# Row norms of a small language model tower: application moved from VectorE to ScalarE and GpSimd

### What does this kernel compute?

```python
def _layernorm(x, axis=-1, eps=1e-05):
    m = jnp.mean(x, axis=axis, keepdims=True)
    v = jnp.var(x, axis=axis, keepdims=True)
    return (x - m) / jnp.sqrt(v + eps)

h = tok(x, ...)                                   # embedding, attention, MLP
h = h + attn(_layernorm(h), W_qkv, W_proj)        # causal, 12 heads of 16
h = h + ffn(_layernorm(h), ...)                   # router, experts, attention
# ffn itself starts with (x - mu) * rsqrt(var + 1e-6) * gamma1 + beta1
```

### What was edited?

For each row norm GpSimd now makes two more values behind the power: mean times rstd, and then that product times -1, the offset `shift`. ScalarE computes x * rstd + shift with one Identity activation for each half. VectorE keeps the statistics only. ScalarE's token and causal pipelines become one stage longer; their last steps (`tok_end`, `causal_end`) run later in its program. The scratch of GpSimd's indirect DMA is set to 8192.

```diff
-        half_neg = sb("half_neg", [P, 3])
+        half_neg = sb("half_neg", [P, 5])
+        shift, shift3, shift4 = two("shift", [P, HALVES]), two("shift3", [P, HALVES]), two("shift4", [P, HALVES])
...
# GpSimd
+            def row_power(RSTD, SHIFT, RV, have, freed, sig_out, n):
+
+                power(RSTD[:], RV[:, :, 1], 0, have, freed, sig_out, n)
+                pool.wait_ge(sig_out.sem, sig_out.done(n, 1))
+                nc.gpsimd.tensor_tensor(SHIFT[:], RV[:, :, 0], RSTD[:], ALU.mult).then_inc(sig_out.sem, 1)
+                pool.wait_ge(sig_out.sem, sig_out.done(n, 2))
+                nc.gpsimd.tensor_tensor(SHIFT[:], SHIFT[:], half_neg[:, 3:5], ALU.mult).then_inc(sig_out.sem, 1)
...
-                    power(rstd3[s][:], rv3[s][:, :, 1], s, S["ve3"], S["x3"], S["rs3"], n)
+                    row_power(rstd3[s], shift3[s], rv3[s], S["ve3"], S["x3"], S["rs3"], n)
...
# ScalarE
+            def row_apply(src, dst, RSTD, SHIFT, rs_, out_sig, freed, n):
+
+                act.wait_ge(rs_.sem, rs_.done(n))
+                for f in freed:
+                    act.wait_ge(f.sem, f.freed(n))
+                for h in range(HALVES):
+                    i = nc.scalar.activation(dst(h), src(h), ACT.Identity, bias=SHIFT[:, h:h + 1], scale=RSTD[:, h:h + 1])
+                i.then_inc(out_sig.sem, 1)
...
# ScalarE, token step: behind the copy of y1T, ahead of the exponentials
+                if norm2:
+                    n, s = norm2
+                    row_apply(tile_of(H, n), tile_of(X, n), rstd[s], shift[s], B_["rs"], B_["x"], [], n)
...
# ScalarE, causal step: behind the exponentials, ahead of raw_heads
+                if last:
+                    n, s = last
+                    row_apply(lambda h: x3[s][:, h], tile_of(X, n), rstd4[s], shift4[s], C_["rs"], C_["x"], [], n)
+                if back:
+                    n, s = back
+                    row_apply(lambda h: h2[s][:, h], lambda h: x3[s][:, h], rstd3[s], shift3[s], S["rs3"], S["x3"], [S["x3T"], C_["x"]], n)
...
-            pipeline(act, causal_step, 4, late={2: second_layer, SEQS + 2: first_layer})()
+            causal_end = pipeline(act, causal_step, 5, late={2: second_layer, 3: tok_end, SEQS + 2: first_layer})
...
             choice_exp(1)
+            causal_end()
...
# VectorE: row_apply and its three calls are gone; row_stats waits earlier
-            def row_apply(src, dst, RV, RSTD, rs_, out_sig, freed, n):
-                dve.wait_ge(rs_.sem, rs_.done(n))
-                for f in freed:
-                    dve.wait_ge(f.sem, f.freed(n))
-                for h in range(HALVES):
-                    i = nc.vector.tensor_scalar(dst(h), src(h), RV[:, h, 0:1], RSTD[:, h:h + 1], ALU.subtract, ALU.mult)
-                i.then_inc(out_sig.sem, 1)
...
-    nc = bacc.Bacc("TRN2", target_bir_lowering=False, num_devices=1)
+    nc = bacc.Bacc("TRN2", target_bir_lowering=False, num_devices=1, dynamic_dma_scratch_size=8192)
```

More of the change, by code:

```diff
@@ L256, in head_signals @@
             names = {
-                "bn": 1, "ag": 1, "ve": 1, "rs": 1, "x": 1, "xh": 1, "xc": 1, "xT": 1, "xTs": 1,
+                "bn": 1, "ag": 1, "ve": 1, "rs": 3, "x": 1, "xh": 1, "xc": 1, "xT": 1, "xTs": 1,
                 "qq": 1, "hq": 1, "qk": 1, "v": 1, "hi": 1, "lo": 1, "vs": 1,
@@ L269, in build @@
         B_ = head_signals("b", len(CAUSAL1), len(CAUSAL2), {
-            "cut": 2, "pj": 1, "h2": 1, "bn3": 1, "ag3": 1, "ve3": 1, "rs3": 1, "x3": 1, "base": 1,
+            "cut": 2, "pj": 1, "h2": 1, "bn3": 1, "ag3": 1, "ve3": 1, "rs3": 3, "x3": 1, "base": 1,
             "x3T": 1, "x3Ts": 1, "lg": 1, "lgs": 1})
@@ L344, in settle, with tile_of, tile @@
             eng.wait_ge(ld_const, 32)
+        def tile_of(T, n):
+            def tile(h):
+                if isinstance(n, int):
+                    return T[:, 2 * n + h, 0:DIM]
+                return T[:, bass.ds(2 * n + h, 1), 0:DIM].rearrange("p a b -> p (a b)")
+            return tile
         def tiles(T, n):
@@ L413, in _ @@
                                         bass.IndirectOffsetOnAxis(ap=idx[:, t:t + 1], axis=0)).then_inc(rows_first if t < 2 * HALVES else rows_in, 16)
-            pool.wait_ge(dve_consts, 6)
+            pool.wait_ge(dve_consts, 7)
             def power(out, var, s, have, freed, sig_out, n):
@@ L458, in tok_step @@
                     S = B_
-                    power(rstd[s][:], rv[s][:, :, 1], s, S["ve"], S["x"], S["rs"], n)
+                    row_power(rstd[s], shift[s], rv[s], S["ve"], S["x"], S["rs"], n)
             tok_end = pipeline(pool, tok_step, 5, late={SEQS: lambda: stage(0, 0), SEQS + 2: lambda: stage(1, 1)})
@@ L469, in causal_step @@
                     n, s = last
-                    power(rstd4[s][:], rv4[s][:, :, 1], s, C_["ve"], C_["x"], C_["rs"], n)
+                    row_power(rstd4[s], shift4[s], rv4[s], C_["ve"], C_["x"], C_["rs"], n)
                 def cut(n, s, k):
@@ L575, in high_halves, with tok_step @@
                     nc.scalar.activation(wqkv[:, k], wqkv_raw[:, k], ACT.Copy, scale=WS).then_inc(weights_hi, 1)
-            def tok_step(new, heads, norm1, mlp):
+            def row_apply(src, dst, RSTD, SHIFT, rs_, out_sig, freed, n):
[5 more added lines that the diff above has]
+                i.then_inc(out_sig.sem, 1)
+            def tok_step(new, heads, norm1, mlp, norm2):
                 if new:
@@ L602, in soon_x @@
                 evac(xT[s][:].rearrange("p a b -> p (a b)"), bank(0).bitcast(F16), S["xT"], used, S["xTs"], n)
-            pipeline(act, tok_step, 4, late={2: high_halves, 3: lambda: folded(2, W12, 7, DIM),
-                                             SEQS + 2: lambda: soon_x(B_, 0, 0, B_["v"])})()
+            tok_end = pipeline(act, tok_step, 5, late={2: high_halves, 3: lambda: folded(2, W12, 7, DIM),
+                                                       SEQS + 2: lambda: soon_x(B_, 0, 0, B_["v"])})
             act.wait_ge(slots_set, 9)
@@ L645, in heads_T, with causal_step @@
                 evac(OT[s][:].rearrange("p a b -> p (a b)"), bank(6)[0:CH, :], S["o2"], used, S["o2s"], n)
-            def causal_step(soon, new, mid, back):
+            def causal_step(soon, new, mid, back, last):
                 S = B_
@@ L745, in _ @@
             nc.vector.memset(half_neg[:, 0:2], -0.5).then_inc(dve_consts, 1)
+            nc.vector.memset(half_neg[:, 3:5], -1.0).then_inc(dve_consts, 1)
             nc.vector.memset(mean_of[:], 1.0 / P).then_inc(dve_consts, 1)
@@ L798, in row_stats @@
                 dve.wait_ge(ag.sem, ag.freed(n))
+                dve.wait_ge(rs_.sem, rs_.freed(n))
                 for h in range(HALVES):
@@ L803, in row_stats @@
                 dve.wait_ge(bn.sem, bn.done(n))
-                dve.wait_ge(rs_.sem, rs_.freed(n))
                 for h in range(HALVES):
@@ L879, in tok_step @@
                     whole_norm_stats(r1[s][:], bs[s], mv[s], a_res, a_bn, a_ag, a_sq, n)
-                if norm2:
-                    n, s = norm2
-                    row_apply(tile_of(H, n), tile_of(X, n), rv[s], rstd[s], S["rs"], S["x"], [], n)
                 if new:
@@ L1020, in causal_step @@
                     row_stats(lambda h: h2[s][:, h], bsr3[s], rv3[s], EPS_ROW, S["bn3"], S["ag3"], S["ve3"], S["rs3"], n)
-                if last:
-                    n, s = last
-                    row_apply(lambda h: x3[s][:, h], tile_of(X, n), rv4[s], rstd4[s], C_["rs"], C_["x"], [], n)
                 if mid and isinstance(mid[0], int) and mid[0] == SEQS - 1:
@@ L1027, in causal_step @@
                     queries(S, *new)
-                if back:
-                    n, s = back
-                    row_apply(lambda h: h2[s][:, h], lambda h: x3[s][:, h], rv3[s], rstd3[s], S["rs3"], S["x3"], [S["x3T"], C_["x"]], n)
                 if new:
@@ L1121, in _ @@
             pe.wait_ge(ld_const, 32)
-            pe.wait_ge(dve_consts, 12)
+            pe.wait_ge(dve_consts, 13)
             pe.wait_ge(slots_set, 9)
@@ L1241, in first_products @@
                 pe.wait_ge(ld_attn, 32)
-                pe.wait_ge(dve_consts, 14)
+                pe.wait_ge(dve_consts, 15)
                 pe.wait_ge(a_ss.sem, a_ss.done(SEQS - 2))
```

### What did one profiled run look like?

The page is one execution under the profiler, slowest core; times in us unless marked ns, Lnnn a source line. Parts: engine busy times, 40 slices in busy tenths (PEclk is TensorE's granted clock), DMA queues, the critical chain, the costliest instruction groups (busy, mean ns, idle before and its releaser), DMA issues. The chain is left out here.

```text
span 550.0 us, 11357 instructions
## 1 busy us (share of the span) xinstructions
PE 437.6 (80%) x4248; PEld 324.2 (59%) x4248; DVE 359.6 (65%) x774; ACT 260.5 (47%) x372; POOL 215.3 (39%) x297
## 2 busy tenths in 40 slices
PE   0798898975465889989988642678899999999985
PEld 0677786865424457556755432454676776767654
DVE  4003588788665678898899688878885564655601
ACT  0012444451207156355535461247859669577580
POOL 3711135465605232563355326604045242521333
PEclk9889899897657799999999875769999999999989
DMA  4901100000000000000000400000000000000000
GB/s 166 358 14 45 72 0 1 0 1 0 1 1 1 1 1 2 2 2 1 0 0 1 151 1 0 1 2 2 1 1 17 15 2 14 14 0 15 1 15 30
DMA packets 6171, 13.13 MB, mean 24 GB/s; under 512 B 914, under 2 KB 5108, under 8 KB 5492
## 3 DMA queue, kind: packets, MB, share of 16 engines
q1 hardware_dynamic: 5364, 11.02, 5.8%
q0 software_dynamic: 768, 1.57, 0.9%
HBM read 11.02 MB, written 1.57 MB: 23 GB/s over the span
## 5 line engine op out<-in xcount | busy, mean ns | idle before, releaser
L929 DVE TENSOR_REDUCE QS<-PS 128x4 f16<-128x1024 f32 (+2 forms) x88 | 99.6, 1176 | 32.5 <-PE PS L1097 31.3
L636 ACT ACTIVATE PT<-PS 128x1024 f32<-128x1024 f32 (+1 forms) x88 | 84.4, 996 | 24.4 <-PE PS L1097 24.4
L1097 PE MATMUL PS<-QT 64*128 64x256 f16 (+1 forms) x768 | 65.0, 269 | 14.7 <-ACT PT L636 6.9
L551 POOL TENSOR_TENSOR fold<-H,fold 128x512 f16<-128x512 f32 x24 | 27.1, 1159 | 84.8 <-ACT H L731 84.8
L1097 PEld LDWEIGHTS PS<-QT 64*128 64x128 f16 x768 | 24.9, 96 | 53.4 <-issue 24.1
L1258 PE MATMUL PS<-ident,QS 128*128 128x128 f16 x576 | 41.1, 230 | 17.5 <-DVE QS L895 16.1
L1097 PE MATMUL PS<-PT,VA 128*32 128x256 f32 (+1 forms) x768 | 50.8, 373 | 2.6 <-POOL PT L478 2.4
L1258 PEld LDWEIGHTS PS<-ident,QS 128*128 128x128 f16 x576 | 36.4, 104 | 21.3 <-issue 14.6
L420 POOL TENSOR_TENSOR rstd<-rv,half_neg 128x2 f32<-128x2 f32 x24 | 17.2, 715 | 70.8 <-DVE rv L809 70.2
L478 POOL TENSOR_SCALAR_AFFINE_SELECT PT<-PT 128x1536 f32<-128x1536 f32 x16 | 24.8, 1550 | 42.5 <-ACT PT L636 42.5
L561 ACT COPY xT<-PS 128x1024 f16<-128x1024 f16 x16 | 16.2, 1012 | 45.1 <-PE PS L1220 45.1
(11 more groups left out here) (166 smaller groups left out, 953.4 us busy)
## 6 DMA issues: line engine op xcount, KB each, us to landing
fold<-in_fold_l SPq DMA_DIRECT2D x2, 1158.0 KB, 6.0
PT<-in_w SPq DMA_DIRECT2D x1, 2016.0 KB, 7.8
fold<-in_w SPq DMA_DIRECT2D x1, 1536.0 KB, 6.2
out<-h SPq DMA_DIRECT2D x8, 192.0 KB, 2.0
fold<-in_fold_r SPq DMA_DIRECT2D x1, 1152.0 KB
PT<-in_wqkv SPq DMA_DIRECT2D x1, 576.0 KB, 14.1
X<-in_emb,idx POOLq DMA_INDIRECT x16, 6.4
pos<-in_pos SPq DMA_DIRECT2D x1, 192.0 KB, 6.3
```

What stands on the lines that cost most here:

```text
L551: nc.gpsimd.tensor_tensor(hidl[s][:, ks], hidf[:, ks], hidh[s][:, ks], ALU.subtract).then_inc(S["hl"].sem, 1)
L636: nc.scalar.activation(dst, pair_view(6 - 2 * (k % 2), nh // 2, w), ACT.Exp, scale=SCALE).then_inc(S["exp"].sem, 1)
L929: nc.vector.tensor_reduce(dst, pair_view(2 * (k % 2), nh // 2, w), AX.X, ALU.max, negate=True).then_inc(S["max"].sem, 1)
L1097: return nc.tensor.matmul(out, l, r, start=start, stop=stop, skip_group_check=free)
```

### How fast was the old version?

| | |
|---|---|
| time, median of 3 runs | 552.67 us (552.12 to 553.13) |
| the profiled execution's own time | 551.79 us |
| its span | 550.0 us |
| PE busy | 437.6 us (80%) |
| DVE busy | 359.6 us (65%) |
| ACT busy | 260.5 us (47%) |
| POOL busy | 215.3 us (39%) |

### What was predicted before the run?

No single engine was taken to bound the whole kernel, with VectorE nearly always busy in the token and causal stages. Terms: -4.5 - 1.5 - 3 + 2 + 2.8 = -4.2 us, giving 548.5 us, range 542.5 to 555.0.

### Did it help?

The kernel now needs 1.7% less time.

| | before | after |
|---|---|---|
| time, median | 552.9 us (552.12 to 554.13) | 544.39 us (541.04 to 547.40) |
| ratio | | 0.9832, 95% interval 0.9801 to 0.9864 |
| span of the profiled execution | 550.0 us | 542.5 us |

The changed kernel is 8.5 us faster, where 4.2 us were forecast. The page's first part of the kernel after, busy time by engine: VectorE lost 27.0 us (359.6 before), ScalarE gained 21.8 (260.5), GpSimd 8.5 (215.3).

A forecast was written before the change was run, and what follows sets the result against it.

The forecast's parts named there:

- The gain of a causal step: Causal stage: 0.75 us a step from VectorE's removed tensor_scalar pairs, over six full steps, 4.5 us.
- the gain counted for the token steps: Token stage: about 3 us gained, 0.67 us in each of four to five steps.
- GpSimd's two extra products: Causal stage: about 0.3 us each, delaying the second causal cut; allowed to take half of what VectorE gains.
- The step in which the expert choice fills VectorE: One step apart from the six full causal steps: about 1.5 us gained.
- both losses: Causal to last stage: router logits about 2 us later, first scores about 2.8 us later.
- The terms named for it: First xT copy of the last stage: waits for last norm's power, products and activations; first scores about 2.8 us later.
- ScalarE had room: Causal step: ScalarE idles 5.88 us, so the two activations, estimated at 0.8 us a pair, hide there.

### Why was the prediction right in its direction and short by half?

It forecast 548.5 us, 4.2 us faster, and 8.5 us were measured: 544.39 against 552.9 us. Three steps failed. A held-up pair of VectorE between the token and the causal steps had been counted at nothing. The gain of a causal step had been halved. And the gain counted for the token steps did not come. In the two profiles the first causal copy even came 1.3 us later than before (a causal copy is VectorE's copy of the queries with their maxima, one in each causal step), and 8.8 us were won from there to the end.

**The main cause.** VectorE was the engine that held the causal steps, and the two tensor_scalar pairs of a step cost it more than their own time, since GpSimd's instructions hold them up. With the pairs put back on VectorE as work that nobody reads, while ScalarE still makes the norms, a causal step took 18.69 us, against 18.68 before and 17.34 after, and the kernel 554.63 us, as much as before the change (ratio 1.0021, 0.9995 to 1.0048). The step is the proof; the totals agree in part by chance, as one stretch stayed 4.3 us shorter than before and another 5.1 us longer. With bn_stats of nearly the same length in their place it took 547.53 us and 17.86 us a step. So about 0.5 of the 1.34 us a step are VectorE's plain time and about 0.8 the held-up tensor_scalar. The bn_stats pair is up to 0.06 us shorter than an undisturbed tensor_scalar pair, so with two pairs a step the second share may be about 0.1 us too large.

The Trainium skill, page "SBUF — State Buffer", section "Who interferes with whom", says that VectorE in its two-port modes and GpSimd contend for a shared pair of ports, that the one that issues first keeps the pair for its whole instruction, and that VectorE instructions with at most one SBUF input outside the two-port modes do not contend. The trace agrees: tensor_scalar on 128x192 took 0.37 us as a rule and up to 3.47 us where a GpSimd instruction of 3.42 us had begun 0.07 us sooner; the 48 bn_stats put back took 335 to 361 ns each.

**The causal steps: right mechanism, too small a size.** The forecast let GpSimd's two extra products, by delaying the second causal cut, take back half of VectorE's gain, and counted 0.75 us a step. Its estimate of 0.3 us a product was 0.20. The cut did start 0.57 us later against the query copy, but the maxima still ran almost unbroken (5.31 us against 5.21). The step gained 1.34 us; over the six steps from the second to the eighth causal copy that is 7.5 us (111.11 to 103.63), where 4.5 had been counted. The step in which the expert choice fills VectorE lies behind these copies. It was forecast to gain 1.5 us and gained 2.1 (sixth to seventh copy of router logits, 17.44 to 15.38 us).

**A held-up pair between the stages: counted at nothing.** The row of the token norm gave a longest instruction of 3468 ns beside a median of 374, and the sum used the median alone. Two pairs there took 4 us each, each begun 0.07 us behind a long GpSimd instruction. The second lies between the first and the second causal copy; without it VectorE came to the next queries 4.6 us sooner. The whole stretch shrank by 5.9 us (25.77 to 19.89). The other 1.2 us are 24 transposes on TensorE that ran at the lower clock level before and at the higher one after (2.72 and 1.50 us). They are not clearly of the change: in three of the five kernels without the held-up pair they took 2.72 us as well. With the token norm alone put back on VectorE both pairs returned (4.03 and 4.01 us), that stretch took 25.79 us again, and the kernel 549.31 us against 554.06 before on the same chip.

**The token steps: the forecast gain of 3 us did not come.** The forecast called VectorE nearly always busy there; it was busy for 73% of the token steps, against 85% of the causal ones. From the fourth to the eighth row maxima it took 46.5, 47.4 and 46.9 us in the three kernels whose VectorE applies that norm, and 47.4 to 49.4 in the four where ScalarE does so ahead of the exponentials (in two of these VectorE has the work put back; with the norm behind them it took 48.3). VectorE was free 0.66 us sooner, but the maxima came only 0.11 us sooner behind the power (2.26 us against 2.37): a small VectorE instruction just ahead of them was held up beside GpSimd's addition, 0.81 us against 0.35. ScalarE's exponentials began 0.7 us later, but with the norm moved behind them the kernel took 542.84 us, not clearly less than 544.39, and the maxima were 11.65 us apart as before the move.

One loss has its place in the traces. The copy of the first causal xT stands behind a token norm in ScalarE's program. It started 2.0 us behind the start of the copy ahead of it in all five kernels in which ScalarE applies that norm, and 0.48 us in the other three (139.07 to 141.09 after, 137.09 to 137.57 before). TensorE waited for it 3.08 us in place of 1.57. No run moved it. In all, from the first row-norm power to the first causal copy it took 85.2, 88.0 and 87.9 us with the token norm on VectorE and 86.2 to 89.8 with it on ScalarE. Which part of this ScalarE's program makes and which the granted clock stays open.

**The way to the expert steps: both losses came, the second larger.** 2 + 2.8 us were forecast. The last router logits did come late: from the seventh to the eighth copy of logits it took 12.41 us, against 10.24 before, so 2.2 us were lost. The 2.1 us won in the step ahead, with the expert choice, hid this: from the eighth causal copy to the last logits it took 29.46 us before and 29.57 after. The xT copy behind the last norm in ScalarE's program cost 3.9 us more (last logits to first expert copy, 28.58 to 32.50). The terms named for it add up to 3.6 and not to 2.8 us, as the power's own 0.72 us had been left out. With the norm moved behind that copy, the way from the eighth causal copy to the first expert copy took 58.05 us, against 62.07 and against 58.04 before the change, and the kernel 541.87 (538.56 to 542.88).

**Outside the sum: the start.** The profiled executions differ by 3.3 us before the first row norm, with nothing of the change in between but the scratch and one memset of 0.06 us; with the scratch alone the kernel took 553.42 against 554.06 us. From 20 to 40 us the granted clock was 0.74 before and 1.00 after, and between these in six further kernels. The first power came at 82.20 and 81.51 us in the two kernels without the change, and at 78.87 to 82.14 in the six with all or most of it. So this part of the profile's difference is put down to the executions, not to the change.

**In the causal steps ScalarE had room, as forecast.** A pair takes 0.98 us, estimated at 0.8, within idle time that was 5.88 us and is 2.79. The Trainium skill, page "ScalarE: Activation LUTs", section "Table sets: the hidden batching unit", says that identity is in every set; the traces agree: 29 table loads before and 29 after.

### What carries over to other kernels?

Work on VectorE beside a busy GpSimd is priced by its longest instances in the trace, not by its median: what moves away takes its held-up instances along, and another instruction form of the same length can be held up far less. What moves to an engine with idle time takes a place in that engine's program: look for what stands behind it there, and let a copy that starts the next stage go first.

### What did the runs show of the hardware?

- A pair of tensor_scalar of 0.66 us took 4.03 us where it began 0.07 us behind GpSimd's 3.42 us instruction; a pair of the same form, put back beside the changed GpSimd program with two products of 0.20 us ahead of that instruction, slipped through in 0.67 us.
- Small instructions are held up as well. In a causal step, before and after the change, a tensor_scalar on 128x2 that takes 0.17 us as a rule took 1.10 and 1.09 us beside GpSimd's first causal cut of 1.55 us. This wait is still there.
- The first stretch of the program, the same in all eight kernels but for one memset of 0.06 us and the scratch, ran at differing clocks. Granted clock from 20 to 40 us, and start of the first row-norm power: 0.74 and 82.20 us; 0.83 and 81.51 to 82.14 (three kernels); 0.91 and 80.44 to 80.52 (three); 1.00 and 78.87. A single profile's difference of 3 us ahead of a change need not be an effect of it.
